# Two adapter layers on one core: A products with high and low part as one operand, stores of the last tiles by direct DMAs, a new order of the first loads

## The chip, the cores and the metric

One core of a Trainium2 chip runs the kernel. The metric is the device time of one execution in microseconds (us); the median of the runs stands for a kernel. All times below are us unless another unit is named. The engines are called as the profile calls them: PE (TensorE, with PEld for its weight loads), DVE (VectorE), ACT (ScalarE), POOL (GpSimd) and SP (SyncE); a q behind a name is its sequencer or its DMA queue.

## The reference

64 sequences of 32 tokens with 512 features go through two layers. In the first, each sequence has one of 16 full weight matrices; in the second, all share one matrix and a bias, and each sequence adds a LoRA product of rank 16 from one of 32 slots. Both layers add their input again.

```python
# x (64, 32, 512); ids in 0..15; slots in 0..23 of 32; everything float32
w = L0_weight[ids]                                  # (64, 512, 512)
x = x + einsum('bsi,boi->bso', x, w)
A, Bm = lora_As[slots], lora_Bs[slots]              # (64, 512, 16), (64, 16, 512)
h = einsum('bti,bir->btr', x, A)
x = x + (einsum('bti,oi->bto', x, W) + b + 2.0 * einsum('btr,bro->bto', h, Bm))
```

## The kernel before, in words

**Plan.** The kernel first sorts the sequences by adapter, most frequent adapter first, with a few small products and comparisons (lines 585 to 631). The result is a small table in SBUF: the order of the sequences ("ranks"), the adapter of each visit, and the places to read and write. Sequencers read registers out of it (`load_values`), so addresses of loads and slices are known only when it is ready.

**x.** SP loads x in 8 pieces of 2 tiles of 128 tokens (line 206). PE turns every tile with four transposes (`turn_x`, line 425), with a few products that only keep it busy in between (`keep_warm`, line 418); ACT and DVE copy the turned tiles to `x_all` (`raw_x`, lines 333 and 641, DVE those in `RAW_BY_DVE`) and then, rank by rank, into sorted order in `xx` (`own_rank`, lines 337 and 645).

**Layer 0.** 16 visits, one for each adapter (`window(v)`, line 481): 16 products in float32, which PE takes in two passes each, over at most `CAPS[v]` sequences (8 for the first visit, 4 for the last nine). POOL has added the identity to each weight block before (`add_identity`, line 278, counted by `w_diag`), so the product is x + xW. ACT takes the first half of the result back to `xx` and DVE the second (`take_x1`, lines 342 and 650). The weight blocks, 1 MB each, come through seven slots of `w_raw`, in the order of `item(v)`; layer 1's weights `w1` are one more item, at the place `W1_ITEM` = 3. Slots from `STAGE` = 3 on hold x at first.

**Layer 1.** 16 tiles of 128 tokens, two to a pair g. All of its products are in float32r, one pass, with operands split into a high and a low part: high is ACT's rounding copy, low is DVE's subtraction (`split_w1`, lines 329 and 636; `split_own`, lines 350 and 654; `split_a`, lines 356 and 659; `split_b`, lines 362 and 663). A product is then hi·hi + hi·lo + lo·hi. `base(t)` (lines 491 to 493) multiplies a tile by w1 with 12 products. `turn_a(g)` (line 465) turns a pair's 128 rows of lora_a inside an odd visit, ahead of its last quarter; `lora_h(g)` (lines 502 to 504) multiplies both tiles of the pair by all 128 columns of A: 12 products of 256 columns. Of that result only the own sequence's 16 rows count for each token, so DVE multiplies by a mask (`own_h`, line 670), ACT and DVE split what is left (`split_h`, lines 370 and 677) into high and low rows of `h_parts`, and `adapted(t)` (lines 511 and 512) multiplies by B's high and low part into the same sum. DVE adds the bias (`take_out`, line 684) and POOL stores the tile with an indirect DMA, one row of the output for each token (`store`, line 293).

**Order.** The order of work on every engine is written out by hand. On PE it is: window v; behind an even v from 2 on `lora_h` and `base` of one tile; behind an odd v from 3 on `adapted`, `base`, `adapted`. So pair g's `lora_h` follows visit 2g + 2, and the last pair has no visit behind it:

```python
            lora_h(PAIRS - 1)
            base(TILES - 2)
            adapted(TILES - 2)
            base(TILES - 1)
            adapted(TILES - 1)
```

SP issues, once the table is ready: the weights of visits 0, 1 and 2, w1, the eight pieces of lora_a for pair 0, and the weights of the next visits. POOL takes the arrivals in this order too, and issues the indirect loads of lora_b and the stores in between. Sequences beyond a visit's cap would be done again one by one at the end (`redo`); the loop runs zero times here.

Of the kernel before, what the change touches and what calls it, by code (L numbers as in the profile page):

```python
# [4 lines left out]
B, T, D = 64, 32, 512  # L5
# [29 lines left out]
def tiles_before(v):  # L35
    return min(TILES, -(-min(sum(CAPS[:v + 1]), B) // G))


T_ROW, T_LORA, T_ADAPTER_OF, T_ADAPTER, T_TO, T_FROM, T_COUNT, T_REDO = 0, 64, 128, 192, 208, 224, 240, 256
NTABLE = 257  # L40
PLAN_DIAG, PLAN_PLACE, PLAN_ALL = 15, 20, 24

NW, NX, NB, NO = 3, 4, 4, 3
W1_ITEM = 5


# [6 lines left out]
W1_ITEM = 3  # L53
PIECES = 8
PER_PIECE = TILES // PIECES
TURN_BANKS = 5
RAW_BY_DVE = (11, 13, 15)
# [19 lines left out]

def two_adapter_layers(nc, x, meta, weights, w1, bias, lora_a, lora_b, consts, out):
# [4 lines left out]
    with ctx:  # L83
# [6 lines left out]
        cst = sb("cst", [P, NCONST])  # L90
        ident = cst[:, IDENT:IDENT + P]
# [32 lines left out]
        h_own = sb("h_own", [P, 2 * P])  # L124
# [6 lines left out]
        Hb, S = PB[:, 2, :], PB[:, 3, :]  # L131
        bc_ps = PB[0:B, 2, 0:2 * B]
# [7 lines left out]
        x_in = [sem(f"x_in{k}") for k in range(PIECES)]  # L140
        a_in = [sem(f"a_in{k}") for k in range(2)]
        b_in = [sem(f"b_in{k}") for k in range(NB)]
        o_out = [sem(f"o_out{k}") for k in range(NO)]
        s_plan, caps_ready = sem("s_plan"), sem("caps_ready")
# [4 lines left out]
        pads_ready, w_diag = sem("pads_ready"), sem("w_diag")  # L149
# [7 lines left out]
        h_done, h_own_ready, h_hi_ready, h_lo_ready = sem("h_done"), sem("h_own_ready"), sem("h_hi_ready"), sem("h_lo_ready")  # L157
        tile_done, o_ready = sem("tile_done"), sem("o_ready")
# [26 lines left out]
        def x_piece(k):  # L185
            i = PER_PIECE * k
            return w_raw[:, STAGE + i // C, i % C:i % C + PER_PIECE, :]

# [7 lines left out]

        def redo_count(eng):
            eng.wait_ge(redo_ready, 1)
            return eng.value_load(table[0:1, T_REDO:T_REDO + 1], min_val=0, max_val=B)

        @block.sync
        def _(sp):
            sp.dma_start(mt[:, :], meta).then_inc(s_meta, 16)
            for k in range(PIECES):
                rows_of = PER_PIECE * P
                sp.dma_start(x_piece(k), x[rows_of * k:rows_of * k + rows_of, :].rearrange("(t p) d -> p t d", p=P))\
                    .then_inc(x_in[k], 16)
# [598 lines left out]
```

## Time and profile before

| | |
|---|---|
| median of 3 runs | 168.21 (167.41 to 168.85) |
| profiled execution | 167.26 |
| its span, first to last instruction | 164.9 |
| PE busy | 152.1 (92% of the span), 988 products |
| DVE, ACT, POOL busy | 70.1, 55.1, 59.5 |
| DMA | 33.27 MB, 202 GB/s over the span |

The span is what the trace covers; the 2.4 between it and the execution's time lie around it. PE's busy share says that PE is the engine with the most work, not that it is the bound all the time: products overlap in the trace, and a stretch in which it waits is no longer seen in a sum.

### The profile page before, as it was taken

How to read it: one execution, taken by the hardware profiler on the slowest of the kernel's cores; microseconds unless marked ns; L12 is line 12 of the kernel's file. 1: busy time of each engine (PE TensorE's matmuls, PEld its weight loads, DVE VectorE, ACT ScalarE, POOL GpSimd, SP SyncE). 2: the span in 40 equal slices, each digit the busy share in tenths (PEclk: the TensorE clock that was granted, in tenths of full speed). 3: DMA queues.
4: the chain of work that ended last, by engine and by line, in shares of the span. 5: the costliest groups of instructions: out<-in, count | busy, mean ns of one | idle time of the engine just before them, and what ended most of it. 6: DMA issues, size and time to landing. Idle time of an engine off the chain costs nothing.

```text
span 164.9 us, 3027 instructions
## 1 busy us (share of the span) xinstructions
PE 152.1 (92%) x988; PEld 138.1 (84%) x988; DVE 70.1 (43%) x145; ACT 55.1 (33%) x128; POOL 59.5 (36%) x55
## 2 busy tenths in 40 slices
PE   2899989997999999999999999999999999999930
PEld 1589878996899999999899998989898989998820
DVE  1622520249424426441734363455457543428410
ACT  3147533362326043603461445142204220442200
POOL 2000346338500482048405822580277028003220
PEclk9999999999999999999999999999999999999995
DMA  5999999999999858194918561341224012300211
GB/s 167 316 393 342 321 419 324 388 408 328 372 329 329 335 142 330 22 318 127 363 19 341 185 288 34 95 140 55 90 101 125 6 66 88 106 0 28 103 78 52
DMA packets 10528, 33.27 MB, mean 202 GB/s; under 512 B 2000, under 2 KB 3216, under 8 KB 8464
## 3 DMA queue, kind: packets, MB, share of 16 engines
q1 hardware_dynamic: 7808, 24.48, 42.4%
q0 software_dynamic: 2560, 8.39, 14.2%
q10 hardware_dynamic: 144, 0.20, 0.4%
q8 instruction: 9, 0.15, 0.4%
q14 instruction: 7, 0.06, 0.1%
HBM read 28.87 MB, written 4.19 MB: 201 GB/s over the span
## 4 chain that ended last, share of the span: by engine, by line
PE 88%; issue 3%; DVE 2%; DMA 2%; POOL 1%; ACT 0%; ACTq 0%; POOLq 0%; DVEq 0%
PE PA L481 42%; PE PB L491 8%; PE PB L492 8%; PE PB L493 8%; PE PA L425 5%; PE PB L502 2%; PE PB L503 2%; PE PB L504 2%; PE PB L465 2%; PE PB L512 2%; PE PB L511 2%; DMA mt<-meta 2%; PE PB L418 1%; POOL out L293 1%; PE PB L425 1%
## 5 line engine op out<-in xcount | busy, mean ns | idle before, releaser
L481 PE MATMUL PA<-xx,w_raw 128*128 x512 | 72.2, 297 | 0.7 <-ACT xx L337 0.7
L481 PEld LDWEIGHTS PA<-xx,w_raw 128*128 128x128 f32 x512 | 69.8, 191 | 2.9 <-issue 1.1
L293 POOL DMA_INDIRECT out<-o_tok,rows x16 | 18.8, 1177 | 69.3 <-DVE o_tok L684 69.0
L278 POOL TENSOR_TENSOR w_raw<-w_raw,cst 128x512 f32<-128x512 f32 (+1 forms) x18 | 22.7, 1259 | 26.9 <-DMA w_raw<-weights 24.6
L342 ACT ACTIVATE xx<-PA 128x256 f32 (+4 forms) x16 | 6.9, 431 | 48.5 <-PE PA L481 48.5
L492 PE MATMUL PB<-w_lo,own_hi 128*128 128x512 f32 x56 | 22.0, 393 | 0.0
L491 PE MATMUL PB<-w_hi,own_hi 128*128 128x512 f32 x56 | 22.0, 393 | 0.0
L493 PE MATMUL PB<-w_hi,own_lo 128*128 128x512 f32 x56 | 21.8, 389 | 0.0
L287 POOL DMA_INDIRECT b_raw<-lora_b,lora_rows x16 | 16.9, 1054 | 3.8 <-issue 3.5
L659 DVE TENSOR_TENSOR a_lo<-PB,a_hi 128x512 fp32r<-128x512 f32 x8 | 5.5, 692 | 26.6 <-ACT a_hi L356 26.6
L684 DVE TENSOR_TENSOR o_tok<-PB,bias_sb 128x512 f32<-128x512 f32 x14 | 9.5, 686 | 14.0 <-PE PB L512 14.0
L650 DVE COPY xx<-PA 128x256 f32 (+4 forms) x16 | 7.6, 478 | 18.3 <-PE PA L481 18.2
L370 ACT ACTIVATE h_parts<-h_own 64x128 fp32r<-64x128 f32 x16 | 4.9, 309 | 25.4 <-DVE h_own L670 25.2
L493 PEld LDWEIGHTS PB<-w_hi,own_lo 128*128 128x128 f32 x56 | 10.5, 188 | 2.3
L677 DVE TENSOR_TENSOR h_parts<-h_own,h_parts 64x128 fp32r<-64x128 f32 x16 | 11.1, 692 | 3.2 <-ACT h_parts L370 3.0
L491 PEld LDWEIGHTS PB<-w_hi,own_hi 128*128 128x128 f32 x56 | 10.5, 188 | 2.2
L492 PEld LDWEIGHTS PB<-w_lo,own_hi 128*128 128x128 f32 x56 | 10.5, 188 | 2.0
L350 ACT ACTIVATE own_hi<-xx 128x1024 fp32r<-128x1024 f32 x8 | 8.5, 1061 | 9.7 <-DVE xx L650 8.6
L337 ACT ACTIVATE xx<-x_all 128x128 f32 x48 | 11.3, 300 | 0.9 <-DVE x_all L641 0.7
L502 PE MATMUL PB<-own_hi,a_hi 128*128 128x256 f32 x32 | 9.7, 302 | 1.4 <-issue 1.4
L663 DVE TENSOR_TENSOR b_lo<-b_raw,b_hi 128x512 fp32r<-128x512 f32 x16 | 10.4, 688 | 1.3 <-ACT b_hi L362 1.1
L654 DVE TENSOR_TENSOR own_lo<-xx,own_hi 128x1024 fp32r<-128x1024 f32 x8 | 9.7, 1218 | 2.2 <-ACT own_hi L350 1.2
(95 smaller groups left out, 158.9 us busy)
## 6 DMA issues: line engine op xcount, KB each, us to landing
w_raw<-weights SPq DMA_DIRECT2D x15, 1024.0 KB, 10.5
w_raw<-x SPq DMA_DIRECT2D x8, 512.0 KB, 7.8
a_raw<-lora_a SPq DMA_DIRECT2D x64, 32.0 KB
w_raw<-weights SPq DMA_DIRECT2D x2, 512.0 KB, 4.8
w_raw<-w SPq DMA_DIRECT2D x1, 1024.0 KB, 13.4
b_raw<-lora_b,lora_rows POOLq DMA_INDIRECT x16, 5.2
bias_sb<-bias SPq DMA_DIRECT2D x1, 256.0 KB, 13.1
out<-o_tok,rows POOLq DMA_INDIRECT x16, 3.5
```

The lines of the kernel that those rows point to most:

```text
L278: pool.tensor_tensor(own, own, ident.unsqueeze(1).to_broadcast([P, blocks, P]), ALU.add).then_inc(w_diag, 1)
L287: pool.indirect_dma_start(b_raw[:, t % NB, :], None, lora_b, bass.IndirectOffsetOnAxis(ap=lora_rows[:, t:t + 1], axis=0))\
L293: pool.indirect_dma_start(out, bass.IndirectOffsetOnAxis(ap=rows[:, t:t + 1], axis=0), o_tok[:, t % NO, :], None).then_inc(o_out[t % NO], 16)
L337: act.activation(xx[:, :, at:at + T], x_all[:, :, bass.ds(row, T)], ACT.Copy).then_inc(ranks_by_act, 1)
L425: mm = pe.transpose(turn_bank(i)[:, P * c:P * c + P], tile_in(i)[:, P * c:P * c + P], ident)
L481: mm = pe.matmul(banks(h)[:, ob % 2, 0:n], w_raw[:, slot, c, P * ob:P * ob + P], xx[:, c, bass.ds(at, n)], start=(c == 0), stop=(c == C - 1))
L491: pe.matmul(y_of(t), own_hi[:, k, c, ts], w1_hi[:, c, :], start=(c == 0), stop=False)
L492: pe.matmul(y_of(t), own_hi[:, k, c, ts], w1_lo[:, c, :], start=False, stop=False)
L493: pe.matmul(y_of(t), own_lo[:, k, c, ts], w1_hi[:, c, :], start=False, stop=False)
L502: pe.matmul(Hb[:, 0:2 * P], a_hi[:, ac], own_hi[:, g % 2, c, :], start=(c == 0), stop=False)
L663: dve.tensor_tensor(b_lo[:, t % 2, :], b_raw[:, t % NB, :], b_hi[:, t % 2, :], ALU.subtract)\
L677: ins = dve.tensor_tensor(h_parts[free, ts], h_own[own, ts], h_parts[own, ts], ALU.subtract)
```

## The change

- **A products.** `a_parts` holds, for each half (one tile's 64 columns of A), the high and the low columns side by side, 128 in all; `own` holds the high and low part of the tokens side by side. `lora_h` multiplies them in one: for each tile j of the pair, four products over the features, each 128 rows (64 high, 64 low) by 256 columns (128 tokens high, the same low). Rows 0 to 63 then hold hi·hi and hi·lo, rows 64 to 127 hold lo·hi; the fourth quarter isn't used. The three parts are put together by ACT (`h_low`) and DVE (a copy, two adds, the mask). `split_h` has one copy and one subtraction, on 64 rows.
- **Last stores.** Tiles 14 and 15 are no longer stored by POOL: SP stores the first two sequences of each, ACT the other two, each sequence by a direct DMA of 32 rows. POOL doesn't wait for stores at its end any more.
- **Warming.** A tile `warm` is set to ones by DVE at the start, and PE runs five `keep_warm` products on it ahead of all else; those between the pairs of x tiles are half as wide.
- **Order.** `W1_ITEM` is 2, so w1 is third in line and visit 2's weights come behind it; `split_w1` stands earlier on ACT and DVE. x comes in 9 pieces, the last two of one tile each. The fourth tile is turned after the table's last products; tile 9 is copied by DVE.

```diff
-W1_ITEM = 3
-PIECES = 8
-PER_PIECE = TILES // PIECES
+W1_ITEM = 2
+PIECES = ((0, 2), (2, 2), (4, 2), (6, 2), (8, 2), (10, 2), (12, 2), (14, 1), (15, 1))
 TURN_BANKS = 5
-RAW_BY_DVE = (11, 13, 15)
+RAW_BY_DVE = (9, 11, 13, 15)
...
+        warm = sb("warm", [P, 2 * P])
...
-        own_hi = sb("own_hi", [P, 2, C, 2 * P], f32r)
-        own_lo = sb("own_lo", [P, 2, C, 2 * P], f32r)
+        own = sb("own", [P, 2, C, 2, 2 * P], f32r)
         a_raw = sb("a_raw", [P, 2, D])
-        a_hi = sb("a_hi", [P, D], f32r)
-        a_lo = sb("a_lo", [P, D], f32r)
+        a_parts = sb("a_parts", [P, C, 2, 2, HALF], f32r)
         b_raw = sb("b_raw", [P, NB, D])
...
-        h_own = sb("h_own", [P, 2 * P])
+        h_low = sb("h_low", [HALF, 2 * P])
+        h_sum = sb("h_sum", [HALF, 2 * P])
+        h_all = sb("h_all", [HALF, 2 * P])
+        h_own = sb("h_own", [HALF, 2 * P])
         h_parts = sb("h_parts", [P, 2 * P], f32r)
...
+        h_by = Hb.rearrange("p (j s t) -> p j s t", j=2, s=2)
+        a_by = S.rearrange("p (c j r) -> p c j r", c=C, j=2)
...
+        def last_rows(eng, j):
+            return [load_values(eng, f"last{t}_", T_ROW + G * t + j, 2, 0, (B - 1) * T) for t in (TILES - 2, TILES - 1)]
+
+        def store_half(eng, t, j, at):
+            eng.wait_ge(o_ready, t + 1)
+            for s in range(2):
+                eng.dma_start(out[bass.ds(at[s], T), :], o_tok[T * (j + s):T * (j + s) + T, t % NO, :]).then_inc(o_last, 16)
...
             free_slot(W1_ITEM)
             sp.dma_start(w_raw[:, W1_ITEM % NW, :, :], w1).then_inc(w_in[W1_ITEM % NW], 16)
+            adapter_in(2)
             lora_a_in(0)
             adapter_in(3)
...
+            at = last_rows(sp, 0)
+            store_half(sp, TILES - 2, 0, at[0])
+            store_half(sp, TILES - 1, 0, at[1])
             for k in range(NO):
-                sp.wait_ge(o_out[k], 16 * len(range(k, TILES, NO)))
+                sp.wait_ge(o_out[k], stored(k))
+            sp.wait_ge(o_last, 2 * G * 16)
...
-            for t in range(NA - LAG, TILES):
-                store(t)
-            for k in range(NO):
-                pool.wait_ge(o_out[k], 16 * len(range(k, TILES, NO)))
...
-                act.activation(a_hi[:, :], S, ACT.Copy).then_inc(a_hi_ready, 1)
+                act.activation(a_parts[:, :, :, 0, :], a_by, ACT.Copy).then_inc(a_hi_ready, 1)
...
             def split_h(g):
+                act.wait_ge(h_done, g + 1)
+                act.activation(pairs(h_low), h_by[HALF:P, :, 0, :], ACT.Copy).then_inc(h_low_ready, 1)
                 act.wait_ge(h_own_ready, g + 1)
                 if g >= 1:
                     act.wait_ge(tile_done, 2 * g)
-                for s in range(2):
-                    ts, own = slice(P * s, P * s + P), slice(HALF * s, HALF * s + HALF)
-                    act.activation(h_parts[own, ts], h_own[own, ts], ACT.Copy).then_inc(h_hi_ready, 1)
+                act.activation(h_parts[0:HALF, :], h_own[:, :], ACT.Copy).then_inc(h_hi_ready, 1)
 
             row = {}
...
+                    if v == LAG - 1:
+                        split_w1(0)
                     take_x1(v, to[v % 4])
...
-                    split_w1(0)
                     split_w1(1)
...
+            at = last_rows(act, 2)
+            store_half(act, TILES - 2, 2, at[0])
+            store_half(act, TILES - 1, 2, at[1])
...
+            pe.wait_ge(warm_ready, 1)
+            keep_warm(5)
             pe.wait_ge(s_cst, 16)
-            keep_warm(2)
...
-            turn_x(3)
...
-            for i in range(C, TILES):
+            for i in range(3, TILES):
                 turn_x(i)
-                if i % PER_PIECE == PER_PIECE - 1:
-                    keep_warm(1)
+                if i % 2 == 1:
+                    keep_warm(1, P)
...
-                for c in range(C):
-                    ac = slice(P * c, P * c + P)
-                    pe.matmul(Hb[:, 0:2 * P], a_hi[:, ac], own_hi[:, g % 2, c, :], start=(c == 0), stop=False)
-                    pe.matmul(Hb[:, 0:2 * P], a_hi[:, ac], own_lo[:, g % 2, c, :], start=False, stop=False)
-                    mm = pe.matmul(Hb[:, 0:2 * P], a_lo[:, ac], own_hi[:, g % 2, c, :], start=False, stop=(c == C - 1))
+                for j in range(2):
+                    for c in range(C):
+                        mm = pe.matmul(h_by[:, j, :, :], a_parts[:, c, j, :, :], own[:, g % 2, c, :, P * j:P * j + P],
+                                       start=(c == 0), stop=(c == C - 1))
                 mm.then_inc(h_done, 1)
...
+            dve.memset(warm[:, :], 1.0).then_inc(warm_ready, 1)
...
             def own_h(g):
+                mask = cst[0:HALF, MASK:MASK + P].unsqueeze(1).to_broadcast([HALF, 2, P])
                 dve.wait_ge(h_done, g + 1)
+                dve.tensor_copy(pairs(h_sum), h_by[0:HALF, :, 1, :]).then_inc(h_sum_ready, 1)
+                dve.wait_ge(h_sum_ready, 2 * g + 1)
+                dve.tensor_tensor(pairs(h_sum), pairs(h_sum), h_by[0:HALF, :, 0, :], ALU.add).then_inc(h_sum_ready, 1)
+                dve.wait_ge(h_sum_ready, 2 * g + 2)
+                dve.wait_ge(h_low_ready, g + 1)
+                dve.tensor_tensor(h_all[:, :], h_sum[:, :], h_low[:, :], ALU.add).then_inc(h_all_ready, 1)
+                dve.wait_ge(h_all_ready, g + 1)
                 if g >= 1:
                     dve.wait_ge(h_lo_ready, g)
-                dve.tensor_tensor(h_own[:, :], Hb[:, 0:2 * P], cst[:, MASK:MASK + 2 * P], ALU.mult).then_inc(h_own_ready, 1)
+                dve.tensor_tensor(pairs(h_own), pairs(h_all), mask, ALU.mult).then_inc(h_own_ready, 1)
 
             def split_h(g):
-                for s in range(2):
-                    ts, own = slice(P * s, P * s + P), slice(HALF * s, HALF * s + HALF)
-                    free = slice(HALF * (1 - s), HALF * (2 - s))
-                    dve.wait_ge(h_hi_ready, 2 * g + s + 1)
-                    ins = dve.tensor_tensor(h_parts[free, ts], h_own[own, ts], h_parts[own, ts], ALU.subtract)
-                ins.then_inc(h_lo_ready, 1)
+                dve.wait_ge(h_hi_ready, g + 1)
+                dve.tensor_tensor(h_parts[HALF:P, :], h_own[:, :], h_parts[0:HALF, :], ALU.subtract).then_inc(h_lo_ready, 1)
...
+                if v == LAG - 1:
+                    split_w1(0)
+                    split_w1(1)
                 if v >= LAG - 1 and v % 2 == 1:
                     split_a((v - LAG + 1) // 2)
                 take_x1(v, to[v % 4])
-                if v == LAG - 1:
-                    split_w1(0)
-                    split_w1(1)
```

## Rows read from the trace of the kernel before

**Rows 1.** page, part 4: the chain that ended last, shares by engine.

```profile
PE 88%; issue 3%; DVE 2%; DMA 2%; POOL 1%; ACT 0%; ACTq 0%; POOLq 0%; DVEq 0%
```

**Rows 2.** that chain, first third, in order of time: start us, us, what.

```profile
19.34 0.70 DVE x_all L641
...
21.26 11.71 PE PA L481 x56
32.97 0.47 PE PB L465 x4
...
40.15 1.43 issue
```

**Rows 3.** timeline of VectorE round that stall: start us, us, instructions.

```profile
36.37 3.43 DVE L636 TENSOR_TENSOR w_lo<-w_raw,w_hi 128x1024 fp32r<-128x1024 f32 x2
...
40.27 1.21 DVE L654 TENSOR_TENSOR own_lo<-xx,own_hi 128x1024 fp32r<-128x1024 f32 x1
```

**Rows 4.** timeline of TensorE's weight loads, the one with a DMA wait.

```profile
32.78 0.42 PEld L465 LDWEIGHTS PB<-cst,a_raw 128*128 128x128 f32 x4 [0.16 <-DMA a_raw<-lora_a]
```

**Rows 5.** the loads of x (line 206): first and last issue, time to landing.

```profile
L206 SPq DMA_DIRECT2D w_raw<-x x8: 462/570/888, 1.4 to 6.0; - x8
...
DMA to landing us min/median/max: 4.1/7.8/9.8
```

**Rows 6.** timeline of the SP queue: start of the issues and their total time.

```profile
16.98 0.90 SPq L240 DMA_DIRECT2D w_raw<-w  x1
18.53 4.34 SPq L234 DMA_DIRECT2D a_raw<-lora_a  x8
```

**Rows 7.** stretches: busy time by engine, clock, DMA share, GB/s.

```profile
14.00:17.00 3.00, 3.00 (x24) 2.70 (x23) 0.27 (x1) 2.27 (x5) 0.00 (x0) 1.00 0.87 282
17.00:20.00 3.00, 3.00 (x23) 2.81 (x22) 1.77 (x3) 1.37 (x3) 0.91 (x2) 1.00 0.97 327
20.00:32.80 12.80, 12.15 (x59) 10.75 (x58) 2.67 (x14) 4.37 (x18) 6.41 (x6) 1.00 1.02 379
```

**Rows 8.** timeline of GpSimd: the identity adds to the third and fourth arrival.

```profile
27.14 1.26 POOL L278 TENSOR_TENSOR w_raw<-w_raw,cst 128x512 f32<-128x512 f32 x1 [0.57 <-DMA w_raw<-weights]
30.41 1.27 POOL L278 TENSOR_TENSOR w_raw<-w_raw,cst 128x512 f32<-128x512 f32 x1 [2.01 <-DMA w_raw<-w]
```

**Rows 9.** the chain in order of time, one LoRA product with its base product.

```profile
107.49 0.12 PE PB L502
...
108.93 0.23 PE PB L491
...
115.68 0.23 PE PB L511
```

**Rows 10.** timeline of VectorE at the last pair of tiles.

```profile
150.89 0.68 DVE L663 TENSOR_TENSOR b_lo<-b_raw,b_hi 128x512 fp32r<-128x512 f32 x1
151.71 0.42 DVE L670 TENSOR_TENSOR h_own<-PB,cst 128x256 f32<-128x256 f32 x1
152.52 0.62 DVE L677 TENSOR_TENSOR h_parts<-h_own,h_parts 64x128 fp32r<-64x128 f32 x2 [0.38 <-ACT h_parts L370]
```

**Rows 11.** timelines of VectorE and of GpSimd at an earlier pair.

```profile
109.77 2.37 DVE L677 TENSOR_TENSOR h_parts<-h_own,h_parts 64x128 fp32r<-64x128 f32 x2 [0.38 <-ACT h_parts L370]
...
110.38 1.30 POOL L278 TENSOR_TENSOR w_raw<-w_raw,cst 128x512 f32<-128x512 f32 x1
```

**Rows 12.** timeline of the last instructions.

```profile
158.09 0.69 DVE L684 TENSOR_TENSOR o_tok<-PA,bias_sb 128x512 f32<-128x512 f32 x1 [2.48 <-PE PA L512]
159.05 0.97 POOL L293 DMA_INDIRECT out<-o_tok,rows  x1 [2.20 <-DVE o_tok L684]
```

**Rows 13.** the indirect stores of the output (line 293): time to landing.

```profile
DMA to landing us min/median/max: 2.7/3.5/6.7
```

**Rows 14.** stretches after TensorE's last instruction, columns as above.

```profile
158.00:160.00 2.00, 0.05 (x1) 0.00 (x0) 0.69 (x1) 0.00 (x0) 0.95 (x1) 1.00 0.04 14
...
162.00:164.90 2.90, 0.00 (x0) 0.00 (x0) 0.00 (x0) 0.00 (x0) 0.00 (x0) 0.50 0.01 3
```

More of the change, by code:

```diff
@@ L75, in up_to, with piece_of @@
     return sum(k < n for k in chosen)
+def piece_of(i):
+    return max(k for k, (first, n) in enumerate(PIECES) if first <= i)
 def two_adapter_layers(nc, x, meta, weights, w1, bias, lora_a, lora_b, consts, out):
@@ L139, in two_adapter_layers @@
         w_first = sem("w_first")
-        x_in = [sem(f"x_in{k}") for k in range(PIECES)]
+        x_in = [sem(f"x_in{k}") for k in range(len(PIECES))]
         a_in = [sem(f"a_in{k}") for k in range(2)]
@@ L185, in x_piece, with pairs @@
         def x_piece(k):
-            i = PER_PIECE * k
-            return w_raw[:, STAGE + i // C, i % C:i % C + PER_PIECE, :]
+            i, n = PIECES[k]
+            return w_raw[:, STAGE + i // C, i % C:i % C + n, :]
+        def pairs(h):
+            return h[:, :].rearrange("p (j t) -> p j t", j=2)
         def y_of(t):
@@ L203, in _ @@
             sp.dma_start(mt[:, :], meta).then_inc(s_meta, 16)
[L204 to L207, printed above, removed]
+            for k, (i, n) in enumerate(PIECES):
+                sp.dma_start(x_piece(k), x[P * i:P * i + P * n, :].rearrange("(t p) d -> p t d", p=P)).then_inc(x_in[k], 16)
             def free_slot(i):
@@ L349, in split_own @@
                     act.wait_ge(tile_done, 2 * g - 2)
-                act.activation(own_hi[:, g % 2, :, :], xx[:, :, 2 * P * g:2 * P * g + 2 * P], ACT.Copy).then_inc(own_hi_ready, 1)
+                act.activation(own[:, g % 2, :, 0, :], xx[:, :, 2 * P * g:2 * P * g + 2 * P], ACT.Copy).then_inc(own_hi_ready, 1)
             def split_a(g):
@@ L380, in _ @@
                     raw_x(i)
[L381 removed]
+                if i == 8:
                     act.wait_ge(table_ready, 1)
@@ L412, in _, with keep_warm @@
             split_b(TILES - 1)
+            at = last_rows(act, 2)
+            store_half(act, TILES - 2, 2, at[0])
+            store_half(act, TILES - 1, 2, at[1])
         @block.tensor
         def _(pe):
-            def keep_warm(times):
+            def keep_warm(times, n=2 * P):
                 for _ in range(times):
-                    pe.matmul(PB[:, 1, 0:2 * P], ident, cst[:, MASK:MASK + 2 * P], start=True, stop=True)
+                    pe.matmul(PB[:, 1, 0:n], warm[:, 0:P], warm[:, 0:n], start=True, stop=True)
             def turn_x(i):
-                pe.wait_ge(x_in[i // PER_PIECE], 16)
+                pe.wait_ge(x_in[piece_of(i)], 16)
                 if i >= TURN_BANKS:
@@ L490, in base @@
                 for c in range(C):
-                    pe.matmul(y_of(t), own_hi[:, k, c, ts], w1_hi[:, c, :], start=(c == 0), stop=False)
-                    pe.matmul(y_of(t), own_hi[:, k, c, ts], w1_lo[:, c, :], start=False, stop=False)
-                    pe.matmul(y_of(t), own_lo[:, k, c, ts], w1_hi[:, c, :], start=False, stop=False)
+                    pe.matmul(y_of(t), own[:, k, c, 0, ts], w1_hi[:, c, :], start=(c == 0), stop=False)
+                    pe.matmul(y_of(t), own[:, k, c, 0, ts], w1_lo[:, c, :], start=False, stop=False)
+                    pe.matmul(y_of(t), own[:, k, c, 1, ts], w1_hi[:, c, :], start=False, stop=False)
             def lora_h(g):
@@ L653, in split_own @@
                 dve.wait_ge(own_hi_ready, g + 1)
-                dve.tensor_tensor(own_lo[:, g % 2, :, :], xx[:, :, 2 * P * g:2 * P * g + 2 * P], own_hi[:, g % 2, :, :],
+                dve.tensor_tensor(own[:, g % 2, :, 1, :], xx[:, :, 2 * P * g:2 * P * g + 2 * P], own[:, g % 2, :, 0, :],
                                   ALU.subtract).then_inc(own_lo_ready, 1)
```

16 lines of the change are left out of this document (6 added, 10 removed).

## The prediction

> **What bounds the kernel now.** (All times in us.) I read the page's chain of waits first. It is 88% TensorE and 3% "issue" [rows 1]: TensorE works nearly without a gap from its first window of layer 0 to its last product, so an edit counts if it takes products from TensorE, closes one of its gaps, or shortens the stretch before the first window or after the last product. Then the chain in order of time. The first window starts at 21.26, right behind the last copy of a turned tile (19.34, 0.70 long); from there everything is TensorE except one gap of 1.43 at 40.15 [rows 2]. VectorE's timeline names the gap. The two subtractions for layer 1's low part (line 636) hold VectorE from 36.37 for 3.43, and own_lo, which the first LoRA product needs, starts only at 40.27 for 1.21; the product follows at 41.58 [rows 3]. Last, the waits for DMA: TensorE has one, 0.16 at 32.78, for the first rows of lora_a, in the middle of the second window [rows 4]. It is short, but it says that TensorE and the stream of loads are level there. A TensorE that comes earlier waits for these rows.
>
> **The head.** The new order of work lets the first window start earlier. SP issues the loads of x between 1.4 and 6.0 and the last one lands 9.8 after its issue, at about 15.8 [rows 5]. A tile's four transposes take 0.47 (line 465's are the same work), the copy 0.70, and 1.22 pass from its end to the window (20.04 to 21.26) [rows 2]: 15.8 + 0.47 + 0.70 + 1.22 = 18.2 if TensorE keeps pace with the loads. Shorter warm-up products between the pairs, one more raw copy on VectorE and the early warming all serve that; the memset and the five early products run while everybody waits for meta and x, and one more x issue is hidden by loads that are queued anyway. So the window could start 3.1 earlier.
>
> I do not count these 3.1. The second window turns lora_a before its last quarter, 11.5 after the first window's start (21.26 to 32.78) [rows 2, 4], so TensorE would ask at about 29.7. The rows of lora_a are issued in both versions behind x, two visits' weights, layer 1's weights and one more visit's: the third and the fourth of these change places, the sum does not. In the trace w1 is issued at 16.98 and lora_a from 18.53 [rows 6], 14 before the rows are used, so an earlier issue does not help by itself. What can help is idle time of the DMA engines. They are busy 1.02 of the time from 20 to 32.8, but 0.87 from 14 to 17 and 0.97 from 17 to 20 [rows 7], where x runs dry and the first weights, which wait for the table, have just been issued. With the fourth tile turned after the table's last products the table is ready sooner, and the weights stand in the queue before x ends. That gives back (1.02 - 0.87) x 3 + (1.02 - 0.97) x 3 = 0.60. So lora_a lands at about 32.2, TensorE waits some 2.5 for it, and the head is worth 0.60, not 3.1. The bounds: nothing, if the idle time comes back elsewhere; the full 3.1, if lora_a lands by 29.7. From 20 on, 12.8 at 379 GB/s moved 4.85 MB [rows 7], while three weight blocks and lora_a are 3.4 MB (9.0): other transfers ran among them, and in strict order lora_a would be there at about 29. I take 0.60, because the row that shows the landing itself is nearer than a rate.
>
> **Layer 1's weights third.** They land where the second visit's weights do now, at 27.1, and GpSimd's add is through at 28.4; the visit's own land at 30.4, through at 31.7 [rows 8], before the third window (about 34). ScalarE's first half now stands before take_x1(1), VectorE's two halves before split_a(0) and take_x1(1). Queued behind them are just these, and they are not due before lora_a has been turned at 32.7 and the second window has ended. 3.43 of subtraction [rows 3] from about 29 on, with ScalarE's second half between, ends near 33. Then own_lo follows the x1 copy by some 3, at about 37.5, and the first LoRA product is due at about 39.5. The 1.43 goes; what is late next is nothing on TensorE's path. If that cover of 2 were gone, up to 1.43 would stay.
>
> **A products.** lora_h falls from 12 products of 256 columns to 8. The twelve take 107.49 to 108.93, 1.44, so 0.12 each [rows 9]; four fewer are 0.48 of TensorE's own time, eight times over. The price is a longer way from the product to h_parts: a copy, an add, a second add and the mask on VectorE in place of one mask (0.42, line 670), while ScalarE lifts the low half; then one ScalarE copy and one subtraction on 64x256 in place of two each. At 0.44 for each dependent VectorE step that is 1.76 + 0.42 + 0.42 = 2.6 against 1.43 now (151.71 to 153.14) [rows 10]. Seven pairs have the base product and the next window as cover: 108.93 to 115.68, 6.75 [rows 9]. After h_parts come two b_lo (0.68 each), so the chain is some 4.0, and 5.7 with one hold by GpSimd: the pair of subtractions took 2.37 at 109.77, round a GpSimd add of 1.30, and 0.62 at the end, where GpSimd is idle [rows 10, 11]. So these seven keep 0.48 each: 3.36. The last pair has only the base product, 2.74 (twelve times 0.23) [rows 9]. Its LoRA product would end 0.48 earlier, at 151.20, but VectorE is on b_lo until 151.57 [rows 10]; 2.6 later it is 154.2, and h_parts is the stationary operand of the product with B, so its load (0.42 for four in a row [rows 4]) still goes ahead: 154.3 to 154.4. Without a wait the product would start at 151.20 + 2.74 = 153.94; today it starts at 151.68 + 2.74 = 154.42. The wait eats the saving, and I count zero, between 0.48 gained (the steps overlap) and 0.5 lost (each takes 0.1 longer).
>
> **The last stores.** Today o_tok is done at 158.78, GpSimd issues at 159.05 for 0.97, and the fastest indirect store lands 2.7 after its start, 161.75 [rows 12, 13]. SP and ACT each issue two halves; the nearest rows are the lora_a issues, 4.34 for eight, 0.54 each [rows 6]. 0.27 + 2 x 0.54 + 1.73 (2.7 less the issue) gives 161.86, no gain. Address work that is done before o_ready comes off that. I take 0.2 of gain, between -0.8 (a landing of the median 3.5) and +0.5. GpSimd's end wait is free: SP waits for the same stores.
> The Trainium skill, DMA: Bandwidth & Descriptors, section "Issuing engines are not separate DMA queues", says that issuing from several engines saves only the sequencers' issue time. The row bears it out as far as it goes, 0.97 of 2.7 being issue; by the rule the term is 0 rather than 0.2, and the time 162.8.
>
> **The sum.** 0.60 + 1.43 + 3.36 + 0.2 = 5.6. The profiled execution took 167.26, so it would be 161.7; it lies 0.95 under the median of the three runs, 168.21, and the median is what will be compared: 162.6.
>
> **Rivals.**
> - Lora_a lands before TensorE asks. For it: the 9.0 worked out above. Against it: the wait of 0.16 that the trace shows although the rows were issued 14 before. Head 3.1 in place of 0.6: 160.1. Chance 0.17.
> - The stream comes no sooner and the last stores land late: 0.60 gone, the 0.2 becomes -0.8: 164.2. For it: x still ends at 15.8 in both. Chance 0.17.
> - The clock falls in the new wait of 2.5. The granted clock is still 1.00 in the two microseconds after TensorE's last product and 0.50 in the last three [rows 14]; the gap of 1.43 left no mark, the next products took 0.12 again. If it falls, the stretch from 32.97 to 40.15 [rows 2] runs at half rate in part: 0 to 7.2 more, half of it taken, 166.2. Chance 0.05. The Trainium skill, TensorE: Matmul & The Clock Gate, section "HAM oscillation — how this bites in real kernels", has this as a rule: waits for DMA between bursts throttle the engine again. Here only a wait longer than any in this trace would show it.
> - The change doesn't do what it says: a moving operand in two runs of 128 streams slower. At the 0.21 of a pass of the first window (11.71 over 56) [rows 2] eight products cost 1.68, more than twelve now; with 8 x 0.24 lost instead of 3.36 gained the time is 167.9. Nothing in the trace has such an operand. Chance 0.04.
> - Slower: the new h chain outlasts its cover. Each hold by GpSimd costs 1.75 (2.37 less 0.62) [rows 10, 11]: 5.7 with one, 7.4 with two, 9.1 with three, against 6.75. Two cost 0.65 in each of seven pairs, 4.6, and nearly cancel the gain; from 7.6 on the kernel is slower, and three make 2.4 x 7 = 16.5, so 179. The rows show one GpSimd add in that stretch, so three is remote. Chance 0.03.
>
> **How the numbers follow.** Forecast 0.54, its own spread about 161.5 to 163.7. The range runs from 159.8 (the first rival with 0.3 more at the last pair) to 164.5 (the second); the last three rivals stay outside. A measurement of this kernel tells about 1% from no change, 1.7: faster holds the forecast, the first two rivals and part of the third, 0.92; same 0.05; slower 0.03.
>
> **What would show it.** Right: one gap of 2 to 3 on TensorE before line 465's first transposes, ended by lora_a's DMA, near 32; no gap before the first LoRA product; that at about 39.5; eight products in 0.96; a wait of about 0.4 before the last pair's product with B, ended by VectorE; last landing near 156.1, in a span of 159.3. Wrong: no gap at lora_a (first rival); a granted clock of 0.5 after it; product spacing above 0.12; gaps before the products with B of the middle pairs.

## The result, and the profile after

The changed kernel takes 157.06 (median of 4, 156.54 to 157.49) against 167.98 for the kernel before beside it: a ratio of 0.9345 [0.9292, 0.9397], some 11 faster. The forecast was 162.6 in 159.8 to 164.5. The sign was right; about half of the gain was not foreseen. The profiled execution took 156.54 with a span of 154.4.

The two traces can be cut at four events that both have. The left columns are read from rows of before [rows 2, 3, 12] and of after (below), each in us:

```
                                                before    after   gained   forecast
start to first window                            21.26    18.62     2.64   3.1
first window to first product with A             20.32    18.87     1.45   1.43 less a wait of 2.5
first product with A to the last o_tok          116.51   112.98     3.53   3.36
last o_tok to the end of the span                 6.81     3.93     2.88   0.2
sum                                             164.90   154.40    10.50   5.6
```

The third line came as forecast. The first is 0.5 short of it; in the second the 1.43 came and the wait of 2.5, which was to give back most of the first, did not. The last is the largest error. First the page's shares of the chain and, under them, the chain of after in order of time (start, length, what), which answer to [rows 1, 2, 9]:

```profile
PE 87%; DVE 6%; DMA 2%; issue 2%; ACT 1%; DVEq 0%; ACTq 0%
...
6.48 1.02 PE PA L439 x8
...
15.99 0.45 PE PA L439 x4
16.46 0.70 DVE x_all L655
...
18.62 11.71 PE PA L495 x56
30.34 0.44 PE PB L479 x4
30.77 6.72 PE PA L495 x40
37.49 0.95 PE PB L516 x8
...
101.24 0.95 PE PB L516 x8
102.20 0.23 PE PB L505
...
108.95 0.23 PE PB L524
```

The 56 passes from 18.62, the first window and three quarters of the second, take 11.71 in both. Behind them stands no wait for lora_a and no "issue" of 1.43: one chain of TensorE from 18.62 to the first product with A (37.49, was 41.58). Eight products with A take 0.95, 0.12 each as before. VectorE's share grew because the chain runs over ScalarE and VectorE from 138.02 to 146.50, up to the one wait shown below. The weight loads of TensorE in that place, with no wait in brackets where [rows 4] has one, then VectorE's subtractions for w1 and own_lo [rows 3]:

```profile
30.02 0.52 PEld L479 LDWEIGHTS PB<-cst,a_raw 128*128 128x128 f32 x4
```

```profile
28.54 1.99 DVE L650 TENSOR_TENSOR w_lo<-w_raw,w_hi 128x1024 fp32r<-128x1024 f32 x1 [0.76 <-ACT w_hi L339]
31.18 1.23 DVE L650 TENSOR_TENSOR w_lo<-w_raw,w_hi 128x1024 fp32r<-128x1024 f32 x1 [0.65 <-ACT w_hi L339]
...
34.72 1.23 DVE L668 TENSOR_TENSOR own<-xx,own 128x1024 fp32r<-128x1024 f32 x1 [0.38 <-ACT own L360]
```

own_lo is done at 35.95, 1.5 ahead of its product. The queue of SP and the stretches of the head (busy time by engine, clock, DMA share, GB/s) answer to [rows 6, 7]:

```profile
13.24 0.43 SPq L249 DMA_DIRECT2D w_raw<-w  x1
...
15.44 5.44 SPq L243 DMA_DIRECT2D a_raw<-lora_a  x8
```

```profile
14.00:17.00 3.00, 3.00 (x26) 2.85 (x26) 1.92 (x3) 1.55 (x3) 0.00 (x0) 1.00 1.10 362
17.00:20.00 3.00, 1.89 (x9) 1.36 (x8) 1.89 (x10) 1.71 (x8) 0.94 (x2) 1.00 1.06 411
```

The idle time of the DMA engines (0.87 and 0.97 before) is gone, as forecast. Now the last pair: VectorE's chain, which answers to [rows 10], and the one wait of TensorE that it causes:

```profile
143.79 0.41 DVE L683 COPY h_sum<-PB 64x256 f32<-64x256 f32 x1
144.24 0.41 DVE L685 TENSOR_TENSOR h_sum<-h_sum,PB 64x256 f32<-64x256 f32 x1
144.68 0.42 DVE L688 TENSOR_TENSOR h_all<-h_sum,h_low 64x256 f32<-64x256 f32 x1
145.13 0.42 DVE L692 TENSOR_TENSOR h_own<-h_all,cst 64x256 f32<-64x256 f32 x1
146.03 0.42 DVE L696 TENSOR_TENSOR h_parts<-h_own,h_parts 64x256 fp32r<-64x256 f32 x1 [0.48 <-ACT h_parts L380]
```

```profile
146.50 0.50 PE L524 MATMUL PA<-b_hi,h_parts 128*128 128x512 f32 x1 [0.26 <-DVE h_parts L696]
```

From 143.79 to 146.45 it is 2.66 (2.6 was forecast). What the last pair gains in all can be read from its first product with A, here before and then after, to the last o_tok (158.09 and 150.47): 8.01 and 8.08.

```profile
150.08 0.28 PE L502 MATMUL PB<-own_hi,a_hi 128*128 128x256 f32 x1
...
142.39 1.12 PE L516 MATMUL PB<-own,a_parts 128*128 128x256 f32 x8
```

The tail: the last o_tok, the issues of the direct stores [rows 12], and their time to landing, which answers to 2.7/3.5/6.7 of the indirect ones [rows 13]:

```profile
150.47 0.69 DVE L702 TENSOR_TENSOR o_tok<-PA,bias_sb 128x512 f32<-128x512 f32 x1 [2.50 <-PE PA L525]
151.32 0.88 ACTq L206 DMA_DIRECT2D out<-o_tok  x2
151.32 0.81 SPq L206 DMA_DIRECT2D out<-o_tok  x2
...
DMA to landing us min/median/max: 1.7/1.9/2.0
```

What the prediction had not looked at is the kernel's closing line, where each sequencer runs one last instruction named DRAIN. Its rows give the duration in ns (least, median, most) and the start; first before, then after:

```profile
L83 POOLq DRAIN  x1: 2678/2678/2678, 161.9 to 161.9; - x1
...
L83 SPq DRAIN  x1: 62/62/62, 162.4 to 162.4; - x1
```

```profile
L74 POOLq DRAIN  x1: 4955/4955/4955, 143.3 to 143.3; - x1
...
L74 SPq DRAIN  x1: 7/7/7, 154.2 to 154.2; - x1
```

Before, GpSimd comes to its drain at 161.9, when its last store has landed, and holds the kernel until 164.6, though SP is there at 162.4. After, GpSimd has nothing to wait for; its drain runs from 143.3 to 148.3 beside TensorE's work, and the span ends 0.2 after SP.

### The profile page after: what moved, and what is told of

It is laid out like the page before. It is cut to its first block, busy times and chain, and to the rows that moved or that the text cites. A ratio compares the mean times of both kernels' runs of the same rounds, so it can differ in the third digit from the quotient of the medians.

```text
span 154.4 us, 3036 instructions
## 1 busy us (share of the span) xinstructions
PE 147.6 (96%) x964; PEld 134.1 (87%) x964; DVE 83.1 (54%) x163; ACT 54.8 (35%) x127; POOL 56.8 (37%) x53
## 4 chain that ended last, share of the span: by engine, by line
PE 87%; DVE 6%; DMA 2%; issue 2%; ACT 1%; DVEq 0%; ACTq 0%
PE PA L495 44%; PE PB L505 8%; PE PB L506 8%; PE PB L507 8%; PE PB L516 4%; PE PA L439 4%; PE PB L479 2%; DMA mt<-meta 2%; PE PB L525 2%; PE PB L524 2%; DVE o_tok L702 1%; PE PB L432 1%; PE PB L439 1%; ACT own L360 1%; PE PA L505 1%
## 5 line engine op out<-in xcount | busy, mean ns | idle before, releaser
L506 PE MATMUL PB<-w_lo,own 128*128 128x512 f32 x56 | 22.0, 393 | 0.0
L505 PE MATMUL PB<-w_hi,own 128*128 128x512 f32 x56 | 22.0, 393 | 0.0
L507 PE MATMUL PB<-w_hi,own 128*128 128x512 f32 x56 | 21.8, 389 | 0.0
L352 ACT ACTIVATE xx<-PA 128x256 f32 (+4 forms) x16 | 6.9, 431 | 29.7 <-PE PA L495 29.6
L301 POOL DMA_INDIRECT b_raw<-lora_b,lora_rows x16 | 15.6, 975 | 3.9 <-issue 3.7
L507 PEld LDWEIGHTS PB<-w_hi,own 128*128 128x128 f32 x56 | 10.5, 188 | 2.3
L505 PEld LDWEIGHTS PB<-w_hi,own 128*128 128x128 f32 x56 | 10.5, 188 | 2.1
L506 PEld LDWEIGHTS PB<-w_lo,own 128*128 128x128 f32 x56 | 10.5, 188 | 2.0
L360 ACT ACTIVATE own<-xx 128x1024 fp32r<-128x1024 f32 x8 | 8.5, 1060 | 10.4 <-DVE xx L664 9.2
L673 DVE TENSOR_TENSOR a_parts<-PB,a_parts 128x512 fp32r<-128x512 f32 x8 | 5.5, 691 | 10.1 <-ACT a_parts L366 10.1
L668 DVE TENSOR_TENSOR own<-xx,own 128x1024 fp32r<-128x1024 f32 x8 | 9.8, 1220 | 2.1 <-ACT own L360 1.6
L380 ACT ACTIVATE h_parts<-h_own 64x256 fp32r<-64x256 f32 x8 | 3.3, 416 | 20.5 <-DVE h_own L692 20.5
L516 PE MATMUL PB<-own,a_parts 128*128 128x256 f32 x64 | 9.6, 293 | 0.0
L432 PE MATMUL PB<-warm 128*128 128x256 f32 (+1 forms) x28 | 8.2, 423 | 1.2 <-DVE warm L595 1.2
```

Of the source, the lines that this page charges most:

```text
L301: pool.indirect_dma_start(b_raw[:, t % NB, :], None, lora_b, bass.IndirectOffsetOnAxis(ap=lora_rows[:, t:t + 1], axis=0))\
L360: act.activation(own[:, g % 2, :, 0, :], xx[:, :, 2 * P * g:2 * P * g + 2 * P], ACT.Copy).then_inc(own_hi_ready, 1)
L505: pe.matmul(y_of(t), own[:, k, c, 0, ts], w1_hi[:, c, :], start=(c == 0), stop=False)
L506: pe.matmul(y_of(t), own[:, k, c, 0, ts], w1_lo[:, c, :], start=False, stop=False)
L507: pe.matmul(y_of(t), own[:, k, c, 1, ts], w1_hi[:, c, :], start=False, stop=False)
L516: mm = pe.matmul(h_by[:, j, :, :], a_parts[:, c, j, :, :], own[:, g % 2, c, :, P * j:P * j + P], start=(c == 0), stop=(c == C - 1))
```

## Experiments

Two theories stood at the start. For the tail: GpSimd's closing drain was on the path and the change hides it; rival: the direct stores land sooner. For the head: the first window starts earlier and lora_a does not end a wait; open was which edit brings the window forward and whether lora_a's early landing was chance. A gain or loss in us is worked out from the ratio and the kernel before beside the run, unless it is said to come from a trace.

**The drain back in its place.** The changed kernel, with GpSimd waiting for the last stores at its end.

```diff
                     lora_b_in(v - LAG + 3)
+            pool.wait_ge(o_last, 2 * G * 16)
```

> The changed kernel, with one wait put back: GpSimd waits at its end until the direct stores have landed. Drain theory: GpSimd's closing drain, 2.68 us behind its last wait in the kernel before, starts behind the last landing again, so the span grows by 2.3 to 2.8 us, to about 157, and the time to 159.5 us. Rival, that the direct stores themselves land sooner and GpSimd's drain is beside the point: no change, 157.1 us, because the stores are the same.

Measured 159.53 (159.04 to 160.60), ratio 0.9546 [0.9484, 0.9607]: slower than the changed kernel by 2.5 between the medians, by 3.4 between the ratios, give or take 1.4. The last o_tok and GpSimd's drain in its profile:

```profile
150.72 0.69 DVE L703 TENSOR_TENSOR o_tok<-PA,bias_sb 128x512 f32<-128x512 f32 x1 [2.49 <-PE PA L526]
...
L74 POOLq DRAIN  x1: 2515/2515/2515, 154.3 to 154.3; - x1
```

From the last o_tok to the end of the span (157.0) it is 6.3. The five traces with the old stores have 6.8 there, the seven with the direct stores and no such wait 3.9 to 4.0. So one wait, which adds no store and no byte, brings back 2.3 to 2.4 of the tail's 2.9, and the stores themselves are worth what is left, about 0.5.

**The stores alone.** The kernel before, with the four direct stores a queue and without GpSimd's end.

```diff
-            for t in range(NA - LAG, TILES):
-                store(t)
-            for k in range(NO):
-                pool.wait_ge(o_out[k], 16 * len(range(k, TILES, NO)))
...
+            at = last_rows(act, 2)
+            store_half(act, TILES - 2, 2, at[0])
+            store_half(act, TILES - 1, 2, at[1])
```

> The kernel before, with only the last stores changed (direct DMAs by SP and ACT, GpSimd free of waits). Drain theory: 0.3 us from the earlier landing and about 2.5 us from the drain, 2.8 us in all, 165.2 us. My prediction's step: 0.2 us, 167.8 us.

Measured 164.47, ratio 0.9832 [0.9740, 0.9925], so 2.8 by itself (1.3 to 4.4). The drain starts long before the end again, and from the last o_tok (158.79) to the end of the span (162.7) it is 3.9, as in the changed kernel:

```profile
L83 POOLq DRAIN  x1: 4953/4953/4953, 151.7 to 151.7; - x1
```

**The A products alone.** The kernel before with the joined operand, the new h chain and nothing else.

```diff
-                for c in range(C):
-                    pe.matmul(Hb[:, 0:2 * P], a_hi[:, ac], own_hi[:, g % 2, c, :], ...)
-                    pe.matmul(Hb[:, 0:2 * P], a_hi[:, ac], own_lo[:, g % 2, c, :], ...)
-                    mm = pe.matmul(Hb[:, 0:2 * P], a_lo[:, ac], own_hi[:, g % 2, c, :], ...)
+                for j in range(2):
+                    for c in range(C):
+                        mm = pe.matmul(h_by[:, j, :, :], a_parts[:, c, j, :, :], own[:, g % 2, c, :, P * j:P * j + P], ...)
```

> The kernel before, with only the A products in the new form. My prediction's step: seven pairs keep 0.48 us each and the last one nothing, 3.4 us, 164.6 us. If the last pair keeps its share too: 3.9 us, 164.1 us. If the moving operand in two runs streams slower: no gain or a loss.

Measured 164.37, ratio 0.9791 [0.9709, 0.9873]: 3.5 (2.1 to 4.9). The stall of the head is as before and the last pair waits as in the changed kernel:

```profile
41.46 1.19 PE L509 MATMUL PB<-own,a_parts 128*128 128x256 f32 x8 [1.47 <-issue]
...
151.08 0.50 PE L517 MATMUL PA<-b_hi,h_parts 128*128 128x512 f32 x1 [0.26 <-DVE h_parts L688]
```

**The order alone.** The kernel before with w1 third and `split_w1` earlier.

```diff
-W1_ITEM = 3
+W1_ITEM = 2
...
+            adapter_in(2)
             lora_a_in(0)
...
+                    if v == LAG - 1:
+                        split_w1(0)
                     take_x1(v, to[v % 4])
```

> The kernel before, with only layer 1's weights third and their split earlier. My prediction's step: the stall of 1.43 us before the first LoRA product goes and nothing else moves, since the rows of lora_a still land at about 32.7: 166.5 us, first LoRA product at about 40.1. Rival, that the place of layer 1's weights in the stream is what lets lora_a land sooner: a landing well before 32.7, with no DMA wait before its transposes; the time would be about the same, because the first window still starts at 21.3.

Measured 165.93 (9 runs), ratio 0.9912 [0.9867, 0.9956]: 1.5 (0.7 to 2.2). TensorE's only wait behind the first products is the one before the first window (21.17); the stall is gone.

**The head alone.** The kernel before with early warming, the nine pieces of x and the new order of turning and copying (the edits of the diff above from `PIECES` to `keep_warm`).

> The kernel before, with only the head changed: early warming, narrower products between the pairs, the fourth tile behind the table, nine pieces of x, tile 9 on VectorE. Theory now: the first window starts at about 18.6 in place of 21.3 and keeps all of it, because lora_a lands at 29 to 31 and not at 32.7; the stall of 1.4 to 2 us before the first LoRA product stays, since layer 1's weights are still fourth; about 2.6 us, 165.2 us. My prediction's step: a wait of 2.5 us for lora_a near 32 and 0.6 us of gain, 167.3 us.

Measured 165.82 (10 runs), ratio 0.9908 [0.9872, 0.9944]: 1.5 (0.9 to 2.1), less than the 2.6 expected. TensorE's waits and, between them, a row of the chain:

```profile
19.27 11.71 PE L483 MATMUL PA<-xx,w_raw 128*128 x56 [1.10 <-DVE xx L648]
39.63 0.36 PE L504 MATMUL PB<-own_hi,a_hi 128*128 128x256 f32 x1 [1.50 <-issue]
...
54.66 3.09 DVE own_lo L657
...
91.35 0.38 PE L504 MATMUL PB<-own_hi,a_hi 128*128 128x256 f32 x1 [0.88 <-DVE own_lo L657]
```

The window starts 1.99 earlier than in [rows 2] and the old stall stays at its size, so an earlier window does not simply lengthen it. What swallows most of the 1.99 in this execution is own_lo, which takes 3.08 in place of 1.22 at the second and at the fourth pair: against [rows 2]'s trace the way from one pair's first product with A to the next grows by 0.4 and 1.1 there (0.88 of it the wait above). That leaves 0.5 in the trace, of an execution of 166.70, 0.9 above the median of the ten.

**Without the early warming.** The changed kernel, TensorE's first products back behind the constants.

```diff
-            keep_warm(5)
             pe.wait_ge(s_cst, 16)
+            keep_warm(2)
```

> The changed kernel without the five early products: two of them behind the constants' arrival, as in the kernel before. If the early work is what lets TensorE keep up with x: the transposes take 0.24 each in place of 0.11 until about 11 us, the first window starts 0.5 to 1.5 us later and the time is 157.6 to 158.6 us. Rival, that the loads of x set the start alone: 18.6 and 157.1 us again.

Measured 159.95, ratio 0.9584 [0.9501, 0.9667]: slower than the changed kernel by 2.9 between the medians, by 4.0 between the ratios, give or take 1.7, and by more than was expected. In the traces the spans differ by 2.9: 2.57 is the later first window, 0.4 an own_lo of 3.06 at the second pair. Its chain:

```profile
6.63 1.90 PE PA L439 x8
...
9.38 1.04 PE PA L439 x4
...
18.80 0.45 PE PA L439 x4
19.27 0.70 DVE x_all L655
...
21.19 0.91 PE PA L495 x3
```

Eight transposes at 6.63 take 1.90, in the changed kernel 1.02 at 6.48. The granted clock in each trace goes with it (the time from which it is at the higher level, 2.4 GHz, with the last landing of x and the start of the last tile's transposes):

```
                     full clock from   last x lands   last tile turned   first window
before                         11.16          15.83              18.87          21.26
without early warming          13.19          15.41              18.80          21.19
head alone                      5.41          16.22              16.64          19.27
changed kernel                  5.60          15.56              15.99          18.62
```

Where the full clock comes late, TensorE falls behind the loads and turns the last tile 3.0 and 3.4 after it has landed; where it comes early, TensorE keeps pace and turns it 0.4 after. All traces agree: in the seven with the early products the first window starts 3.03 to 3.06 behind the last landing of x, whenever that is (15.6 to 16.3), so the loads set it; in the six without, 4.6 to 7.6 behind. What the early products are worth without the new order no run shows, and the new order may be worth more than these two windows (21.26 and 21.19) say, as the clock came up 2.0 later without early warming than in before.

**Before, once more.** The kernel before, unchanged, for a second trace.

> The kernel before once more, unchanged, for a second trace. If the landing of lora_a at 32.7, on which my prediction rested, is the late end of a spread between executions: 29 to 31.5 this time, and no DMA wait before line 465. If it belongs to the program: 32.7 again, with a wait of 0.1 to 0.2 us. The stall before the first LoRA product is there in both cases.

One execution of 168.89: the clock rises at 15.2, the first window starts at 23.20. Lora_a's last landing is at 31.88, TensorE turns it at 34.6, with no wait; the stall is there, at 0.8. TensorE asks late here, but in the three other traces with the window at 21.1 to 21.4 and the old head (stores, products and order alone) lora_a lies 1.1 to 3.3 ahead of it too. So the wait in [rows 4] belongs to that execution. Over all traces with lora_a in this place in the queue (its 120th of 128 pieces, the last one, and TensorE's start on it):

```
                        120th     last    TensorE starts
before                  29.86    32.73    32.8 (waits 0.16)
before, once more       30.19    31.88    34.6
stores alone            28.92    29.40    32.7
A products alone        29.47    31.43    32.5
order alone             29.50    30.61    32.5
head alone              29.02    30.30    30.6
without early warming   28.71    29.78    32.5
changed kernel          28.34    29.97    30.0
drain back              29.19    29.92    30.2
changed, once more      29.10    30.66    30.7 (waits 0.25)
another last pair       30.41   > 31.1    31.2 (waits 0.50)
```

The last landing lies anywhere from 29.4 to 32.7, while the 120th varies by 2.1 only (the last row is the next experiment's, where the record of the last pieces is missing). The row that the prediction built on was the late end of that spread. The mean of the 120th is 29.6 in the five traces with the old head and 29.1 in the six with the new one: that the stream comes some 0.6 sooner isn't contradicted, though the difference is less than the spread.

**Another order at the last pair.** The changed kernel, with VectorE's bias addition ahead of own_lo and b_lo there.

```diff
+                    if v == NA - 1:
+                        split_own(PAIRS - 1)
+                        split_b(TILES - 2)
```

(and the same calls taken out above and below it.)

> The changed kernel, with VectorE's order at the last pair changed: tile 12's bias add ahead of the low part of the tokens, where VectorE waits for ScalarE, and tile 14's B split ahead of tile 13's bias add. The mask chain then starts as soon as the last LoRA product ends, 0.3 to 0.4 us earlier, and the wait before the last pair's product with B (0.26 in the trace) goes: 0.2 to 0.4 us, 156.8 us, which a measurement can hardly tell. If the wait has another cause it stays.

Measured 157.46, ratio 0.9407 [0.9315, 0.9499], no difference from the changed kernel. The wait of 0.26 is gone, but a middle pair waited 0.88 for own_lo instead. VectorE and GpSimd there:

```profile
85.09 3.07 DVE L668 TENSOR_TENSOR own<-xx,own 128x1024 fp32r<-128x1024 f32 x1 [0.59 <-issue]
```

```profile
84.78 0.99 POOL L307 DMA_INDIRECT out<-o_tok,rows  x1 [2.01 <-DVE o_tok L702]
85.79 1.28 POOL L292 TENSOR_TENSOR w_raw<-w_raw,cst 128x512 f32<-128x512 f32 x1
```

Too small an effect to tell from the spread; inconclusive.

**Lora_a later.** The changed kernel with lora_a's loads one visit's weights further back.

```diff
-            lora_a_in(0)
             adapter_in(3)
+            lora_a_in(0)
```

> The changed kernel with the eight loads of layer 0's lora_a issued behind the weights of visit 3 instead of ahead of them. Theory (the prediction's own mechanism holds, only its landing time was wrong): the bytes ahead of lora_a grow by one visit's weights, so lora_a lands at some 32 to 33 us instead of 29.4 to 30.0, TensorE waits for it at the transposes of A for 2 to 3 us (the idle row names the DMA), the first product with A starts near 39.7 to 40.2 instead of 37.2 to 37.5, and the time is 159.2 to 160.0. Rival (the clock falls in the wait): the wait is followed by a stretch at half clock, some 2 us more, 161.5 to 162. Rival (the order on the queue doesn't set the landing): no wait, 156.5 to 157.5.

One execution: 163.23, span 161.1. Lora_a lands at 33.81 and TensorE waits 3.36 for it. The chain and, under it, the stretches (columns as above):

```profile
33.85 1.12 PE PB L479 x4
34.97 9.13 PE PA L495 x40
44.10 0.95 PE PB L516 x8
```

```profile
33.80:36.00 2.20, 2.15 (x8) 2.04 (x9) 0.36 (x1) 0.60 (x1) 0.31 (x1) 0.50 1.02 411
36.00:38.00 2.00, 2.00 (x7) 1.82 (x6) 0.33 (x1) 0.00 (x0) 1.85 (x2) 0.50 1.12 266
38.00:40.00 2.00, 2.00 (x8) 2.00 (x8) 1.42 (x6) 1.06 (x1) 1.02 (x2) 0.57 0.98 325
40.00:42.00 2.00, 2.00 (x15) 2.00 (x14) 1.14 (x1) 0.39 (x1) 1.79 (x1) 1.00 1.03 395
```

The clock falls in the wait: the granted clock is 0.50 from 32.9 to 39.7. The four transposes and the stretch behind them take 1.12 + 9.13 where the changed kernel needs 0.44 + 6.72, so the fall costs 3.1 on top of the wait. The wait is somewhat longer than the 2 to 3 of the expectation's first theory. The clock rival of the expectation holds, and costs more than it said.

**Lora_a earlier.** The edit of the last pair above, and lora_a's loads ahead of visit 2's weights.

> The changed kernel with lora_a's loads issued one visit earlier, ahead of visit 2's weights, and the short order of VectorE's work at the last pair. Theory (lora_a no longer ends TensorE's wait, since the transposes of A start some 30.0 us in behind the base products): it lands near 27 us, nothing else changes, 156.5 to 157.5. Rival (the base products' weights then land later and hold them): a DMA wait of up to 1 us in the base products, 157.5 to 158.5. Rival (lora_a still sets the head): 155.5 to 156.3.

Measured 157.30, ratio 0.9373 [0.9277, 0.9468]. 120 of the pieces are there by 27.6, there is no wait, and nothing that can be told from the spread is won: in the changed kernel lora_a is in time or nearly so (29.97 for TensorE's 30.02).

**The changed kernel, once more.**

> The changed kernel unchanged, a second execution and trace: 156.5 to 157.5, with lora_a's last landing between 29.4 and 30.5 and no wait of TensorE for it beyond 0.5 us, if the absence of that wait is a property of the order of the loads; if the first trace had an early landing by chance, a wait of up to 2.5 us at the transposes of A and up to 159.5 us.

Measured 157.73 (156.86 to 159.24), ratio 0.9423 [0.9317, 0.9529]. The first window starts at 19.09, and the wait for lora_a is 0.25, at the weight loads.

## Why the prediction was wrong

**The tail, 0.2 forecast and 2.88 found.** The step that failed is "GpSimd's end wait is free: SP waits for the same stores." SP does wait for them, but behind its wait GpSimd still has a drain of 2.68 to run, and it came to it last. The trace of before showed it: 161.75, the landing worked out there, is 3.1 short of the span's end at 164.9, and the text never asked what filled the rest. Putting the wait back lengthens the tail by 2.3 to 2.4. The stores themselves gave about 0.5, the upper of the bounds of -0.8 to +0.5.

The Trainium skill, DMA: Bandwidth & Descriptors, section "Issuing engines are not separate DMA queues", was set against this term and would have made it 0. For the stores alone a small value is right (0.5); the gain lay in what GpSimd does at its end, on which that section is silent.

**The head, 0.60 forecast (3.1 less a wait of 2.5) and 2.64 found.** Two steps, one of them right in part by luck. "So the window could start 3.1 earlier" came within 0.5 (18.2 against 18.62), under its own condition, "if TensorE keeps pace with the loads". The condition was not checked. In before it did not hold, and without the five early products it does not hold either, with all the rest of the new order in place: the window starts at 21.19. The prediction named the early warming as one of several edits that "all serve that" and did not say that TensorE's clock decides whether the condition holds; the early products move the window by 2.57 in the trace. And 18.62 is the earliest window of seven (to 19.37), as x landed early in that execution.

"I do not count these 3.1" is the step that turned a good number into a bad one. It took lora_a's landing of 32.7 from one row as fixed. Ten traces put it between 29.4 and 32.7 (in an eleventh the last record is missing), with TensorE asking from 30.0 on in the changed kernel: waits of 0 to 0.5, where 2.5 was forecast. The choice made there, "the row that shows the landing itself is nearer than a rate", was the wrong one of two: the rate had given 29. A wait of 0.16 in one execution did not show that a TensorE that comes earlier must wait for the rest.

**What held.** The stall of 1.43 went with the early subtractions (1.45; 1.5 alone); it is a sample as well, from 0.8 to 2.0 in the traces that have it. The A products gave 3.53 for 3.36 (3.5 alone), of which 0.24 is the first product behind the stall, 0.36 there and 0.12 without it; products of a strided operand take 0.12 as before. The chain of the last pair took 2.66 for 2.6. It ends 0.26 after TensorE is ready, and the first product behind a wait takes longer (0.50), so nothing of the pair's 0.48 is kept (8.08 for 8.01): "I count zero" is what happened. The 56 passes that the rival of the strided operand calls the first window reach into the second; its 0.21 a pass is not changed by that.

**The rivals.** The first, "lora_a lands before TensorE asks", is what happened, with 2.64 for its 3.1; with the drain's 2.4 its 160.1 is 157.7. The second failed in both halves. "The clock falls in the new wait" did not come up, since there was no such wait, but its mechanism is real: a wait of 3.36 brought it down and cost 3.1, where half of the 7.2 was taken, 3.6; the gap of 1.43 had left it up. The Trainium skill, TensorE: Matmul & The Clock Gate, section "HAM oscillation — how this bites in real kernels", says that waits for DMA throttle the engine, and this run agrees. The products with a strided operand at double time and the h chain beyond its cover did not occur.

**Parts and whole.** Stores 2.8, products 3.5, order 1.5 and head 1.5 alone make 9.3 against 11.0 [10.1, 11.9] for the whole (each from its ratio). The rest of 1.7 is within the intervals of the four, 0.6 to 1.6 either way. An own_lo that takes longer in some executions, as in the trace of the head alone, is a candidate for part of it; that is not shown.

**What stays open.** Why lora_a's last eight pieces come 2.9 behind the others in one execution and 0.5 in another wasn't found: the records don't say which DMA engine carried them. That they are eight, as many as the loads, would fit one late engine; it is not shown. And the changed kernel's own spread may be own_lo being held in some executions: eight of the thirteen traces have such an own_lo, the two of the changed kernel none, and three of its variants one each. Whether the times follow it isn't shown. What decides whether it is held wasn't found. And the early warming was not run by itself.

## What to carry to other kernels

Follow the trace to the last instruction of the span: what a sequencer still does behind its last wait is on the path if that wait ends last, so give the final wait to an engine with nothing behind it. Before a stretch is costed as bound by its loads, hold the last landing against the work on it; three microseconds between the two mean that the engine is late, as here, and the time of one and the same instruction early and late in the trace tells whether it is the clock. And one execution's landing time is a sample: where a forecast turns on it, the range has to hold the other answer as well.

## What the hardware showed

GpSimd's closing drain took 2.7 in the five traces where it stood behind the old stores (it began 1.9 after the last issue in before) and 2.5 where it waited for the direct ones. In the changed kernel the sequencer enters it at 143.3, while GpSimd still works on stores until 145.3, and it ends 3.0 later; this one is free, as it lies beside TensorE's work.

VectorE's own_lo took 2.9 to 3.1 nine times in thirteen traces and 1.2 otherwise; each of the nine has a whole GpSimd add of 1.28 inside it. An add that overlaps it in part does not tell: in the changed kernel two do, by 0.4 each, and own_lo takes 1.23. The hold reaches further than [rows 11] alone suggested, since it falls on the first, the second or the fourth pair and then reaches TensorE: 0.4 in six traces at the second pair, 1.1 in two at the fourth (0.88 of it the wait).

The start of full clock varied without an edit: 11.2 and 15.2 in two executions of the kernel before, and the first window with it (21.26 and 23.20). In the six traces without the early products it lies between 10.5 and 15.2, in the seven with them between 4.4 and 6.2.
